# A graph network kernel: loading x in parts from another queue, an earlier start for tiles, and three more head groups

## The edit

Eight things change together. (1) x is loaded by SyncE in 14 parts of 7 blocks of 128 rows, five of them in slots 9 to 13 and nine in slots 20 to 28, in place of ScalarE's load in slot 20. (2) Tiles may start at slot 11 in place of 21, at half the share of VectorE until slot 18 and in half 1 of A alone until slot 20; chunk products start at slot 20, as far as x is loaded. (3) The temporaries are laid out so that half 1 of A lies free of setup tables, and each half is zeroed by itself. (4) Setup steps run in another order, some of them on ScalarE, and the laps are counted with one comparison and a matmul. (5) A tile covers 22.5 f + 1 nodes in place of 23.8 f + 1, where f is the share of edges up to it. (6) There are 123 head groups in place of 120, so 268 slots. (7) SyncE issues the head group's load ahead of the four edge_attr loads of a slot. (8) The wait for biases on TensorE moves from slot 10 to slot 20.

```diff
-HEAD = 120
+HEAD = 123
+TILE_NODES = 22.5
-FIRST_TILES = 21
+FIRST_TILES = 11
+CHECKED_SLOT = 18
+X_LOAD = 7
+X_EARLY = 5
+X_SLOTS = (9, 20)
...
-        return max(2, ceil(23.8 * (t // SLOTS + 1) * GROUP / E) + 1)
+        return max(2, ceil(TILE_NODES * (t // SLOTS + 1) * GROUP / E) + 1)
...
-                lane_left = min(lane_left, 1.2) + LANE_SHARE
-                if c is None:
+                lane_left = min(lane_left, 1.2) + (LANE_SHARE if i >= CHECKED_SLOT else 0.5 * LANE_SHARE)
+                if c is None and i >= X_SLOTS[1]:
...
-                for half in (1, 0):
-                    if filling[half] is None and low <= high:
-                        f = high if half else low
+                for half in (0, 1):
+                    if filling[half] is None and low <= high and (half or i > X_SLOTS[1]):
+                        f = low if half else high
...
-                elif c is not None and h < PAIRS and left >= PAIR_COST:
+                elif c is not None and h < min(PAIRS, pairs_loaded(i)) and left >= PAIR_COST:
...
+            def load_x(k):
+                if k == 0:
+                    sp.wait_ge(dst_turned, 2)
+                    sp.wait_ge(src_ready, SLOTS)
...
+                if k == X_EARLY:
+                    sp.wait_ge(temps_done, 1)
+                lo, hi = k * X_LOAD, min((k + 1) * X_LOAD, BLOCKS - 1)
+                sp.dma_start(x_res[:, lo:hi, :], x[lo * P:hi * P, :].rearrange("(h p) d -> p h d", p=P)
+                             ).then_inc(x_loaded, 16)
...
                     sp.wait_ge(near_ready, i + 1)
+                    a = attr_of(i)
+                    if a is not None and a + HEAD_ATTR_RING < HEAD:
+                        load_head_attr(a + HEAD_ATTR_RING)
                     j = i + ATTR_RING
                     if j < NS:
...
                         load_attr(j)
-                    a = attr_of(i)
-                    if a is not None and a + HEAD_ATTR_RING < HEAD:
-                        load_head_attr(a + HEAD_ATTR_RING)
+                    if i in x_part_at:
+                        load_x(x_part_at[i])
...
-                if i == WIDE_SLOT + 2:
+                if i == 9:
+                    zero_half(1)
+                if i == X_SLOTS[1]:
                     act.wait_ge(temps_done, 1)
-                    for part in range(X_PARTS):
-                        lo, hi = (BLOCKS - 1) * part // X_PARTS, (BLOCKS - 1) * (part + 1) // X_PARTS
-                        S.dma_start(x_res[:, lo:hi, :], x[lo * P:hi * P, :].rearrange("(h p) d -> p h d", p=P)
-                                    ).then_inc(x_loaded, 16)
-                    S.dma_start(x_res[0:LAST_ROWS, BLOCKS - 1, :], x[(BLOCKS - 1) * P:N, :]).then_inc(x_loaded, 16)
+                    zero_half(0)
...
-                    if products_before[c] == 0:
-                        pe.wait_ge(x_loaded, 16 * X_LOADS)
                 for pair in range(lo, hi):
+                    if products_before[c] == 0 and x_loads_for(2 * pair + 2) > x_loads_for(2 * pair):
+                        pe.wait_ge(x_loaded, 16 * x_loads_for(2 * pair + 2))
```

More of the change, by code:

```diff
@@ L177, in build, with pairs_loaded @@
     LANE_SHARE = 3.0
+    X_PARTS = BLOCKS // X_LOAD
+    assert X_PARTS * X_LOAD == BLOCKS
+    x_part_at = {X_SLOTS[0] + k if k < X_EARLY else X_SLOTS[1] + k - X_EARLY: k for k in range(X_PARTS)}
+    def pairs_loaded(i):
+        return sum(X_LOAD for slot in x_part_at if slot <= i - 2) // 2
     LAST_SLOT = NS - LAST_TILES
@@ L197, in beside @@
             while FIRST_TILES <= i < LAST_SLOT:
-                for half in (1, 0):
-                    if filling[half] is None and low <= high:
-                        f = high if half else low
+                for half in (0, 1):
+                    if filling[half] is None and low <= high and (half or i > X_SLOTS[1]):
+                        f = low if half else high
                         filling[half], half_of[f], at[f] = f, half, chunk_first[f]
-                        low, high = (low, high - 1) if half else (low + 1, high)
-                open_ = [f for f in (filling[1], filling[0]) if f is not None and at[f] < chunk_first[f + 1]]
+                        low, high = (low + 1, high) if half else (low, high - 1)
+                open_ = [f for f in filling if f is not None and at[f] < chunk_first[f + 1]]
                 if open_ and lane_left >= lane_cost(at[open_[0]]) and left >= tile_cost(at[open_[0]]):
@@ L247, in build @@
     place_of_piece = [k for k, t in enumerate(tile_seq) for _ in pieces(t)]
-    place_of = {t: k for k, t in enumerate(tile_seq)}
+    first_of_half = {min(k for k, t in enumerate(tile_seq) if half_of[chunk_of[t]] == half): 2 - half for half in range(2)}
     merge_slot = {}
@@ L394, in temp @@
             return early.enter_context(nc.sbuf_tensor(name, shape, dtype))
+        plane_i = temp("plane_i", [P, 2, NG * SLOTS], I32)
+        plane_w = temp("plane_w", [P, NG * SLOTS])
+        assert X_EARLY * X_LOAD * D <= 3 * NG * SLOTS
         first_dst_i = temp("first_dst_i", [P, EARLY, SLOTS], I32)
-        plane_i = temp("plane_i", [P, 2, NG * SLOTS], I32)
         head_dst = temp("head_dst", [P, HEAD, SLOTS])
-        plane_w = temp("plane_w", [P, NG * SLOTS])
         iota_i = temp("iota_i", [P, max(COUNT, 512)], I32)
         spot_i = temp("spot_i", [P, 3], I32)
-        spot = temp("spot", [P, 8])
+        spot = temp("spot", [P, 10])
         row0 = temp("row0", [P, P])
@@ L421, in build @@
         drift = temp("drift", [P, 6, NG])
+        base_lap = temp("base_lap", [P, NS])
         widest = temp("widest", [P, 64])
@@ L425, in build @@
         early.close()
+        assert 3 * NG * SLOTS + EARLY * SLOTS + 9 * TILES + 2 * NG * SLOTS + 8 * NG + 3000 <= BLOCKS * D + BLOCKS * A_HALF
         big = sbuf("big", [P, BIG])
@@ L474, in build @@
         base_spread = sem("base_spread")
+        laps_ready = sem("laps_ready")
+        laps_summed = sem("laps_summed")
+        head_src_ready = sem("head_src_ready")
+        head_dst_kept = sem("head_dst_kept")
+        chunk_base_kept = sem("chunk_base_kept")
         base_kept = sem("base_kept")
@@ L527, in build @@
         pe_waited = sem("pe_waited")
-        X_PARTS = 4
-        ZEROED, ZERO_PARTS = 24, 2
+        ZEROED = 24
         WIDE_SLOT = 18
@@ L533, in build, with x_loads_for @@
         X_LOADS = X_PARTS + 1
+        def x_loads_for(blocks):
+            k = -(-blocks // X_LOAD)
+            return k + 1 if k == X_PARTS else k
         STORES = 16 * (UNITS + 1)
@@ L640, in _ @@
                 load_head_attr(a)
+            def load_x(k):
+                if k == 0:
+                    sp.wait_ge(dst_turned, 2)
+                    sp.wait_ge(src_ready, SLOTS)
+                    sp.wait_ge(weight_ready, SLOTS)
+                    sp.wait_ge(head_dst_kept, 1)
+                    sp.wait_ge(head_src_ready, SLOTS)
+                    sp.wait_ge(head_weight_ready, SLOTS)
+                if k == X_EARLY:
[3 more added lines that the diff above has]
+                             ).then_inc(x_loaded, 16)
+                if k == X_PARTS - 1:
+                    sp.dma_start(x_res[0:LAST_ROWS, BLOCKS - 1, :], x[(BLOCKS - 1) * P:N, :]).then_inc(x_loaded, 16)
             def store(u):
@@ L766, in _ @@
             V.tensor_scalar(spot[:, 5:6], spot[:, 2:3], 1.0, None, ALU.add)
+            V.tensor_scalar(spot[:, 6:7], spot[:, 0:1], float(RS), float(BOUND), ALU.mult, ALU.add)
+            V.tensor_scalar(spot[:, 8:9], spot[:, 0:1], float(LAPS), float(-RS), ALU.is_le, ALU.mult)
+            V.tensor_scalar(spot[:, 9:10], spot[:, 0:1], 1.0, None, ALU.is_ge)
             step(V.tensor_scalar(row0[:, :], iota[:, :], 0.0, spot[:, 3:4], ALU.mult, ALU.add))
+            V.tensor_tensor(spot[:, 7:8], spot[:, 8:9], spot[:, 9:10], ALU.mult)
             V.tensor_scalar(unit_rows[:, :], iota[:, :], 0.0, spot[:, 4:5], ALU.mult, ALU.add)
@@ L817, in turn_src @@
                 ins.then_inc(src_ready, 1)
[L819 to L823, removed]
             def keep_bases():
@@ L856, in find_head_locals @@
             def find_head_locals():
-                step(V.tensor_copy(head_dst[:, :, :], planes[:, 1, 0:HEAD, :]))
+                V.tensor_copy(head_dst[:, :, :], planes[:, 1, 0:HEAD, :]).then_inc(head_dst_kept, 1)
+                dve.wait_ge(head_dst_kept, 1)
                 V.tensor_tensor(local_h[:, :, :], head_dst[:, :, :],
@@ L864, in find_head_locals, with find_laps @@
                 step(V.tensor_copy(attr_base_i[:, :], lap[32:33, 0, 0:HEAD]))
+            def find_laps():
+                V.tensor_scalar(base_lap[:, 0:NS - EARLY], base_t[:, HEAD + EARLY:NG, 0], spot[:, 6:7], None, ALU.is_ge
+                                ).then_inc(laps_ready, 1)
             def make_bases():
[L868 to L873, removed]
+                dve.wait_ge(laps_summed, 1)
+                at = lap[0:1, 1, 0:NS - EARLY]
```

(98 more changed lines are left out.)

## What the kernel has to compute

```python
h = x @ w
agg0 = segment_sum(weight[:, None] * h[src], dst)          # sum over edges
x1 = layernorm(x + relu(agg0 + b))
agg1 = segment_sum(edge_attr, dst)
x2 = layernorm(x1 + relu(concat([x1, agg1]) @ W1.T + b1) @ W2.T + b2)
```

## Baseline

| what | before |
|---|---|
| median of 3 runs | 1489.74 us (1488.87 to 1492.96) |
| the profiled execution's own time | 1488.46 us |
| its span | 1486.7 us |
| TensorE busy (PE) | 1253.3 us, 84% |
| VectorE busy (DVE) | 1050.8 us, 71% |
| ScalarE busy (ACT) | 777.3 us, 52% |
| GpSimd busy (POOL) | 1047.0 us, 70% |
| granted TensorE clock, mean | 0.935 |
| data moved | 191.95 MB, 129 GB/s |

### Its profile

One profiled execution on the slowest core, in us unless ns is written; L12 is line 12 of the kernel. 1 busy time (PEld: TensorE's weight loads), 2 busy tenths in 40 slices (PEclk: granted clock), 3 DMA queues, 4 the chain that ended last, 5 costly groups with the idle time before them and its releaser, 6 DMA issues.

```text
span 1486.7 us, 42761 instructions
## 1 busy us (share of the span) xinstructions
PE 1253.3 (84%) x14234; PEld 870.0 (59%) x14234; DVE 1050.8 (71%) x4419; ACT 777.3 (52%) x2317; POOL 1047.0 (70%) x1089
## 2 busy tenths in 40 slices
PE   3562889888898898888988999989998998998974
PEld 2341556656565665666656657656675676666753
DVE  5971778879887587864875886877768677665443
ACT  7520746554646355554554565564556566555331
POOL 7776677777776777777766777777777777676740
PEclk9555899999999999999999999999999999999987
DMA  6459455555555655555433444434444343333420
GB/s 194 114 146 258 139 156 151 159 150 156 151 161 141 166 157 139 159 153 160 126 97 99 112 112 115 112 103 111 113 110 114 105 110 104 100 106 95 114 80 14
DMA packets 210299, 191.95 MB, mean 129 GB/s; under 512 B 25442, under 2 KB 172752, under 8 KB 210080
## 3 DMA queue, kind: packets, MB, share of 16 engines
q1 hardware_dynamic: 170706, 109.64, 26.2%
q0 software_dynamic: 34656, 71.04, 18.0%
q10 hardware_dynamic: 4718, 8.50, 2.0%
HBM read 182.69 MB, written 6.40 MB: 127 GB/s over the span
## 4 chain that ended last, share of the span: by engine, by line
PE 47%; DVE 16%; DMA 12%; issue 6%; ACT 5%; POOL 5%; SPq 5%; ACTq 2%; DVEq 1%
PE chunk_ps L1513 12%; DMA head_attr<-in_attr_dram 11%; PE tile_ps L1498 11%; POOL rows L710 5%; SPq L627 5%; DVE lanes L1003 4%; PE near_ps L1473 3%; PE dense_ps L1544 3%; PE dense_ps L1547 3%; PE near_ps L1485 3%; PE dense_ps L1557 3%; PE group_ps L1463 2%; ACT big L1290 2%; DVE big L1017 2%; PE group_ps L1453 2%
## 5 line engine op out<-in xcount | busy, mean ns | idle before, releaser
L710 POOL DMA_INDIRECT rows<-in_x_dram,src_s x1083 | 1045.9, 966 | 384.7 <-issue 311.8
L1498 PE MATMUL tile_ps<-keys,lanes 128*128 128x392 bf16 (+3 forms) x2100 | 404.9, 319 | 78.9 <-DVE big L1017 47.1
L1290 ACT ACTIVATE big<-tile_ps 128x294 f32 (+4 forms) x700 | 317.1, 467 | 209.3 <-PE tile_ps L1498 173.6
L1003 DVE TENSOR_SCALAR lanes<-ramp,lane_t,parts_t 128x128 bf16<-128x128 f16 x1440 | 377.6, 337 | 2.8 <-PE tile_ps L1498 2.7
L1265 ACT ACTIVATE weighted<-onehot,weight_s 128x32 f32<-128x32 f32 x1084 | 259.0, 310 | 186.9 <-DVE onehot L779 179.0
L1513 PE MATMUL chunk_ps<-big 128*64 128x128 f32 x4312 | 317.3, 283 | 0.3 <-issue 0.3
L1498 PEld LDWEIGHTS tile_ps<-keys,lanes 128*128 128x128 bf16 x2100 | 167.5, 99 | 253.5 <-issue 84.5
L1513 PEld LDWEIGHTS chunk_ps<-big 128*64 128x64 f32 x4312 | 230.4, 137 | 86.6 <-issue 86.6
L1027 DVE TENSOR_TENSOR area<-area,group_ps 128x128 f32 (+11 forms) x271 | 87.6, 323 | 246.5 <-PE group_ps L1463 243.8
L1274 ACT ACTIVATE staged<-near_ps 128x256 f32<-128x256 f32 (+1 forms) x271 | 113.4, 418 | 219.2 <-PE near_ps L1485 218.8
L1017 DVE TENSOR_TENSOR big<-big,tile_ps 128x98 f32 x458 | 150.9, 330 | 96.4 <-ACT big L1290 84.3
(11 more groups left out here) (180 smaller groups left out, 1065.7 us busy)
## 6 DMA issues: line engine op xcount, KB each, us to landing
attr_sb<-in_attr_dram SPq DMA_DIRECT2D x1048, 64.0 KB
head_attr<-in_attr_dram SPq DMA_DIRECT2D x120, 256.0 KB
rows<-in_x_dram,src_s POOLq DMA_INDIRECT x1083
out_dram<-x SPq DMA_DIRECT2D x32, 192.0 KB
attr_sb<-in_attr_dram SPq DMA_DIRECT2D x8, 256.0 KB
plane_i<-in_dst_dram ACTq DMA_DIRECT2D x1, 780.0 KB, 6.7
plane_i<-in_src_dram SPq DMA_DIRECT2D x1, 780.0 KB, 6.5
plane_w<-in_weight_dram ACTq DMA_DIRECT2D x1, 780.0 KB, 9.2
```

The costliest lines, as they stand in the source:

```text
L710: pool.indirect_dma_start(rows[:, i % ROWS_RING, c, :], None, x, bass.IndirectOffsetOnAxis(ap=src_s[:, i, c:c + 1], axis=0)).then_inc(gath ...
L1003: V.tensor_scalar(lanes[:, k % TILE_RING, r, :], ramp[:, 0:P], lane_t[:, g, s:s + 1], parts_t[:, r, g, s:s + 1], ALU.is_equal, ALU.mult)
L1290: S.activation(A[:, half_of[c], :, bass.ds(at + (node + skip), n - skip)], product[:, :, skip:n], ACT.Copy).then_inc(tile_copied, 1)
L1498: ins = T.matmul(tile_ps[v % TILE_BANKS][:, 0:n * BLOCKS], lanes[:, k % TILE_RING, r, :], keys[:, k % TILE_RING, node * BLOCKS:(node + n) ...
```

## Timing with the edit

The kernel now needs 2.6% less time.

| what | before | after |
|---|---|---|
| median | 1490.49 us (1488.87 to 1492.96, 4 runs) | 1451.99 us (1449.82 to 1455.05, 4 runs) |
| ratio, 95% interval | | 0.9742 (0.9719 to 0.9765) |
| the profiled execution's own time | 1488.46 us | 1455.05 us |
| its span | 1486.7 us | 1453.1 us |
| PE / DVE / ACT / POOL busy, us | 1253 / 1051 / 777 / 1047 | 1255 / 1055 / 781 / 1035 |

A forecast was written before the change was run, and what follows sets the result against it. It took ScalarE, issuing the load of x, as the limit at the start and TensorE as setting the pace later; -15 -12 -13 -16 +19 = -37 gave about 1453 us, range 1430 to 1475.

The forecast's parts named there:

- the stall's term: Slot 20, where ScalarE issues x's load: about 34 us against 5.3, 29 too many; moving it to SyncE nets -15 us.
- The head load first: SyncE's issue order: head load ahead of four other issues takes back a third of TensorE's 40.9 us wait, -13 us.
- The allowance of 1 us for each of 14 slots: Slots where SyncE loads a part of x: its issue and packets ahead of head-group loads cost 1 us each.
- Tiles from slot 11: Early slots, TensorE about 60% busy: roughly 1.3 small tiles per slot, 0.8 us each, over 10 slots, -12 us.
- Narrower tiles and three more head groups: TensorE's work: 5% narrower nodes save 16 us of tile products; wide tiles, chunk and sums, less three slots, add 19.

## Afterwards

### Why the prediction was right in its total and wrong in most of its terms

The forecast was 1453 us, a sum of -15, -12, -13, -16 and +19; measured 1451.99 us. That the total came out so close is luck: only the stall's term came out at its size, and the errors of the others cancel.

**The main cause**, the largest of three parts, is the order of SyncE's issues: the head group's load, which has two buffers, goes ahead of four edge_attr loads, which have four. Put into the kernel before by itself it took the time from 1485.75 to 1467.67 us (ratio 0.9882), 17.6 of some 37 us. Taken out of the changed kernel it gave back 26 to 28 us by the medians, 14 to 20 us by the traces. Added one after another, 123 head groups with narrower tiles brought 7.6 us, the order 16 us and the new start 12 to 14 us. Before, head loads and the four issues ahead of them made up 38% of the chain of waits between 200 and 660 us; after, head loads are 2.7%. The order alone does not bring that: with nothing but the head load put first, SyncE's issues and head loads were still 37% of this chain. With head groups and narrower tiles beside it, and x loaded as before, TensorE had no wait for head loads left.

**The head load first, -13 forecast: right mechanism, sized somewhat too small.** The term took back a third of TensorE's 40.6 us of waiting. With this edit alone the wait fell by 24 us, to 16.6, and the time by 17.6 us (16 in a second pair). The wait is a poor measure of it, though: with head groups and narrower tiles alone it fell by 22 us, to 18.6, and the time by 7.6 us. What the order saves comes mostly behind the slots in which x is loaded: between slots 30 and 125 it is worth 15.5, 13.1 and 16.0 us in three pairs of kernels, the last one with the new start. Whether it is worth more beside the new start, as the 26 to 28 us of the medians say, stays open.

**The stall of x, -15 forecast: about right in sum, from two sizes that were both too small.** ScalarE spends over 30 us on issuing x. With the old start (and the rest as in the changed kernel) two slots last 43.2 us, where the nine behind them take 4.6 us each: some 34 us too many, not 29. The allowance of 1 us for each of 14 slots was low as well: nine of them took 2.2 us more than nine slots after the stall of the old start, the early ones 1.2 us. In the traces the gain from slot 10 to slot 30 is 13 us (117.3 us with x in parts and no early tiles, 130.3 us with the old start). By the ratios of these two kernels, 0.9727 and 0.9839, it is 1.1% or 17 us; either figure includes the new setup order. The Trainium skill (DMA: Bandwidth & Descriptors, Issuing engines are not separate DMA queues) says that DMAs from any engine run on the same 16 DMA engines and that starting them from several only saves the sequencer's issue time, "which is usually small relative to the DMA itself". The trace of the kernel before agrees with the first part: while ScalarE's loads of x moved, SyncE's four edge_attr issues from 121.98 us on held its queue for 19.90 us, against 2.29 us in other slots, and from 117 to 150 us x's queue took 67.8% of the 16 engines' time, the two others 15.7 and 13.3%. The issue time was not small here: the four quarters of x held ScalarE for 0.86, 5.56, 7.74 and 8.14 us, and a rest of 42 KB behind them for 7.96 us. That was the stall.

**Tiles from slot 11, -12 forecast: this step failed.** It reasoned that work done in early slots, where TensorE is 60% busy, is time saved later. Only 18 small tiles fit there, 6.0 us by the kernel's own plan, not the 10 or 12 us counted. Even those bring nothing that can be told from noise: with tiles from slot 21 the changed kernel took 1448.92 us against 1451.67 in the same comparison. Work that leaves a slot saves time only if the slots it leaves get shorter; here they were at slot 125 3 to 6 us later than without early tiles, and made up for some or all of it only behind that.

**Narrower tiles and three more head groups, -16 + 19 = +3 forecast: wrong sign.** Together they took 7.6 us off (6.4 with the head load first). TensorE's work came out near the estimate: tiles' products +2.5 us (forecast -16 + 13), chunk products +10.8 (forecast +10), the four products of the slots that fell away -9.3 (forecast -5). The chunk count used for it was wrong, and so is the count given for the kernel before: each of the 98 matmuls of a chunk leaves two records, so 4,312 records are 22 chunks of 14.4 us, not 44 of 7.2; one chunk was added (4,508 records). What failed is to charge a slot with TensorE's work alone: a slot lasts 5.3 us, and TensorE does nothing in about 15% of the span, so it is likely that three slots fewer save more than their products. By how much is not shown, as head groups and node width were run only together.

Left open: how head groups and width share the 7 us, why they shorten the wait for head loads, and what the new setup order and the later wait for biases are worth by themselves.

### What to carry to other kernels

Where one queue feeds several rings of buffers, let the load with the fewest buffers go first: 2.3 us of issue time ahead of it, in each of some 120 slots, was worth 17.6 us with no other change. When a forecast is a sum, check its terms apart: here the early tiles brought 12 us less than forecast, the head groups with narrower tiles 10 us more and the head load first 3 to 5 us more, and that cancelled but for a few us. Work moved into idle early slots is worth nothing until the later slots are seen to get shorter.

### What the runs showed of the hardware

The issue of a DMA has no fixed cost. The same head load held SyncE's queue for 0.33 us in some slots (at 309.86 us of the kernel after) and for 1.51 us in others (at 126.16 us, beside x's parts), and four edge_attr issues took 2.29 or over 3 us, or 19.90 us while ScalarE loaded x. Nor does the cost go by the size of the load: in the kernel before, ScalarE's issues of four quarters of x took 0.86, 5.56, 7.74 and 8.14 us, and the next one, of 42 KB, took 7.96 us. The DMA engines were busy throughout (share 1.05 from 120 to 140 us); that an issue waits for the loads ahead of it fits this, but no run here tests it. A part of x, which is less than a third of such a quarter, took 0.39 to 2.50 us on SyncE's queue in slots 9 to 13.

TensorE's clock rose earlier with the stall gone: the granted clock was 0.50 between 120 and 140 us before and 0.83 after, with TensorE busy 3.51 and 15.60 us, and 0.82 there without early tiles. Between 100 and 120 us it was 0.65 after, 0.50 without early tiles, and 0.50 too with early tiles and the head load last; what raised it there is open.
